# Placing sorted graph edges: prefix counts on VectorE, or on TensorE with masked copies

## The diff under test

- VectorE's scan, product and sums over all bins go. TensorE totals each bin in each column (`pick`, one accumulation over 25 products), VectorE scans these totals along the 416 columns in 25 partitions, and TensorE adds, for each bin, an upper-triangular product (the count of earlier partitions in the column) and a base of the bin and column (`lay`, `base`).
- The 25 results in PSUM are picked into `place` by masked copies (`copy_predicated`), four PSUM banks in turn.
- `cum` is gone; the layout of the memory inside the adjacency matrix changes. GpSimd clears the first quarter of what ScalarE cleared, ScalarE the rest.
- GpSimd makes `lay`, the record heads and the first two batches. The head holds the target node itself, and `target_rows` has 3125 rows in place of 25 * 128, stored in two pieces per bin.
- Batches 2 to 14 are prepared inside the counting loop, every 16 pairs (before: 2 to 15, every 15), one batch between counting and the convolutions (before two), and ten beside the convolutions (before eight).

```diff
-    EARLY, FIRST, EVERY = 2, 8, 15
-    BESIDE = (2, 10, 18), (2, 10, 18), (2, 8)
+    EARLY, FIRST, EVERY = 2, 5, 16
+    BESIDE = (2, 9, 15, 22), (5, 13, 20), (3, 9, 15)
...
@@ sync
-            qv = qtable.rearrange("(t p) c -> p t c", p=P)
+            qv = qtable.rearrange("(t p) c -> p t c", p=BN)
...
-                sp.dma_start(qv[:, i, :], target_of(i)).then_inc(stored, 16)
+                for a, b in node_parts():
+                    sp.dma_start(qv[a:b, i, :], target_of(i)[a:b, :]).then_inc(stored, 16)
...
@@ gpsimd
+            nc.gpsimd.memset(base[:], 0.0).then_inc(pool_made, 1)
+            ch.link(nc.gpsimd.memset(lay[:].rearrange("k b m -> k (b m)").bitcast(F32), 0.0))
+            pool.wait_ge(loaded_const, 64)
+            ch.link(nc.gpsimd.tensor_copy(lay[0:NB, :, :], ident[0:NB, 0:NB].unsqueeze(2).to_broadcast([NB, NB, P])))
+            nc.gpsimd.tensor_scalar(lay[32:Q, :, :], ident[32:Q, 32:Q].unsqueeze(2).to_broadcast([NB, NB, P]), float(PAIR), None,
+                                    ALU.mult).then_inc(laid_out, 1)
+            pool.wait_ge(laid_out, 1)
+            pool.wait_ge(loaded_dst, 48)
+            nc.gpsimd.tensor_copy(hdr[:, :, 0].bitcast(I32), dst_i[:])
+            nc.gpsimd.tensor_copy(ids_f[:], src_i[:])
+            pool.wait_ge(hots_made, 1)
+            ch.link(nc.gpsimd.tensor_scalar(bins_f[:], int_a[:], float(BN), None, ALU.mult))
+            nc.gpsimd.tensor_tensor(hdr[:, :, 1], ids_f[:], bins_f[:], ALU.subtract).then_inc(heads_made, 1)
+            pool.wait_ge(heads_made, 1)
+            nc.gpsimd.memset(words[:, 0:shared_words], 0.0).then_inc(cleared, 1)
+
+            for j in range(EARLY):
+                bf, a = parts_in_ring(j), attr_in[:, j % ASLOTS, :, :]
+                nc.gpsimd.tensor_copy(ring[:, j, :, 0:2].bitcast(I32), hdr[:, j * BATCH:(j + 1) * BATCH, :].bitcast(I32))
+                pool.wait_ge(attr_sem[j % ASLOTS], attr_landed(j))
+                nc.gpsimd.tensor_copy(bf[:, :, 3, :], a)
+                ch.link(nc.gpsimd.tensor_copy(bf[:, :, 0, :], a))
+                ch.link(nc.gpsimd.tensor_tensor(rest[:], a, bf[:, :, 0, :], ALU.subtract))
+                ch.link(nc.gpsimd.tensor_copy(bf[:, :, 1, :], rest[:]))
+                nc.gpsimd.tensor_tensor(bf[:, :, 2, :], rest[:], bf[:, :, 1, :], ALU.subtract).then_inc(early_prepared, 1)
+            pool.wait_ge(early_prepared, EARLY)
             pool.wait_ge(prefilled, 8 * 16)
+            pool.wait_ge(rows_made, 1)
             for j in range(NBATCH):
-                pool.wait_ge(prepared, j + 1)
+                if j >= EARLY:
+                    pool.wait_ge(prepared, j - EARLY + 1)
...
@@ scalar
-            clear(0, head)
+            clear(shared_words, head)
+            act.wait_ge(picked, NB)
+            clear(hot_at, total)
             act.wait_ge(spans_turned, 1)
             act.wait_ge(prefilled, 8 * 16)
-            clear(head, cum_at)
-            act.wait_ge(ranked, 1)
-            clear(cum_at, cum_at + NB * T // 2)
-            act.wait_ge(hot_free, 1)
-            clear(cum_at + NB * T // 2, total).then_inc(diagonal, 1)
+            clear(head, hot_at).then_inc(diagonal, 1)
+            act.wait_ge(cleared, 1)
...
@@ tensor
+            for b in range(NB):
+                pe.wait_ge(hots_made, b + 1)
+                last = nc.tensor.matmul(ps_total, pick[:, NB - 1 - b:2 * NB - 1 - b], hot[:, b, :], start=(b == 0), stop=(b == NB - 1))
+            last.then_inc(totalled, 1)
...
+            for b in range(NB):
+                if b == 2:
+                    pe.wait_ge(ends_kept, 1)
+                if b >= 4:
+                    pe.wait_ge(picked, b - 3)
+                nc.tensor.matmul(ps_place[b % 4][:], upper16[:], hot[:, b, :], start=True, stop=False)
+                if b == 0:
+                    pe.wait_ge(laid_out, 1)
+                    pe.wait_ge(base_made, 1)
+                nc.tensor.matmul(ps_place[b % 4][:], lay[:, b, :], base[:], start=False, stop=True).then_inc(prefixed, 1)
...
-            for b in range(NB):
-                last = nc.tensor.matmul(ps_rank[:], ident16[:], cum[:, b, :], start=(b == 0), stop=(b == NB - 1))
-            last.then_inc(ranked, 1)
...
@@ vector
             for b in range(NB):
-                last = nc.vector.tensor_scalar(hot[:, b, :], src_bin[:], float(b), None, ALU.is_equal)
-            ch.link(last)
+                nc.vector.tensor_scalar(hot[:, b, :], src_bin[:], float(b), None, ALU.is_equal).then_inc(hots_made, 1)
...
-            ch.link(nc.vector.tensor_tensor_scan(cum2, hot2, hot2, 0.0, ALU.add, ALU.max))
...
-            nc.vector.tensor_tensor(cum[:], cum[:], hot[:], ALU.mult).then_inc(picked, 1)
...
+            v.wait_ge(totalled, 1)
+            v.wait_ge(pool_made, 3)
+            ch.link(nc.vector.tensor_tensor_scan(run, ps_total, base[0:NB, :], 0.0, ALU.add, ALU.max))
+            ch.link(nc.vector.tensor_scalar(total_i[:], run[:, T - 1:T], float(PAIR - 1), None, ALU.add))
+            ch.link(nc.vector.tensor_scalar(total_i[:], total_i[:], 8, None, ALU.logical_shift_right))
+            nc.vector.tensor_copy(pairs[:], total_i[:].to_broadcast([NB, P])).then_inc(pairs_made, 1)
+            ch.link(nc.vector.tensor_tensor(run_i, run, ps_total, ALU.subtract))
+            nc.vector.tensor_scalar(run_lo, run_i, PAIR - 1, None, ALU.bitwise_and)
+            ch.link(nc.vector.tensor_scalar(run_hi, run_i, 8, None, ALU.logical_shift_right))
+            nc.vector.tensor_copy(base[0:NB, :], run_lo)
+            v.wait_ge(begun, 1)
+            ch.link(nc.vector.tensor_scalar(begin[:], ps_begin, 1.0, None, ALU.mult))
+            nc.vector.tensor_scalar(base[32:Q, :], run_hi, begin[:, 0:1], None, ALU.add).then_inc(base_made, 1)
...
             for b in range(NB):
-                o = offs[:, b % 2, :]
-                if b < 2:
-                    ch.link(nc.vector.tensor_scalar(o, hot[:, b, :], off[:, b:b + 1], None, ALU.mult))
-                else:
-                    last = nc.vector.scalar_tensor_tensor(o, hot[:, b, :], off[:, b:b + 1], o, ALU.mult, ALU.add)
-                    last.then_inc(summing, 1)
-                    if b > 2:
-                        v.wait_ge(summing, b - 2)
...
+                v.wait_ge(prefixed, b + 1)
+                if b:
+                    v.wait_ge(picked, b)
+                nc.vector.copy_predicated(place[:], hot[:, b, :].bitcast(mybir.dt.uint16), ps_place[b % 4][:]).then_inc(picked, 1)
...
-            prepare()
             ch.link(nc.vector.tensor_scalar(bin_t[:], ps_src, float(DIV), None, ALU.mult))
...
-            prepare()
             wide = v.value_load(flag_i[0:1, 0:1], min_val=0, max_val=1)
             v.wait_ge(diagonal, 2)
+            v.wait_ge(early_prepared, EARLY)
```

More of the change, by code:

```diff
@@ L135, in gnn_kernel @@
     table = nc.dram_tensor("edge_records", [TRASH + P, REC], F32, kind="Internal").ap()
-    qtable = nc.dram_tensor("target_rows", [NB * P, QL], F32, kind="Internal").ap()
+    qtable = nc.dram_tensor("target_rows", [N, QL], F32, kind="Internal").ap()
     ptable = nc.dram_tensor("source_rows", [NB, P, 3 * HW], BF16, kind="Internal").ap()
@@ L214, in front @@
     total = ACOLS // 2
+    rest = mem("attr_rest", [P, BATCH, ED])
     rank_mem = mem.rest()
-    over = 2 * 4 * 2 * PAIR * 2 + 4 * (TT // 8) * REC + 2 * 2 * NB * T + 256
+    Q = 32 + NB
+    over = 4 * 4 * 2 * PAIR + 4 * (TT // 8) * REC + 2 * NB * P + 2 * NB * T + 256
     head = (total * 4 - over) // 128 * 32
+    shared_words = head // 4 // 32 * 32
     tail = Mem(nc, adj_at + head * 4, adj_end)
@@ L221, in front @@
     pad = tail("pad_records", [P, TT // 8, REC])
-    cum_at = (tail.at - adj_at) // 4
-    cum = tail("bin_cum", [P, NB, T], F16)
+    lay = tail("base_layer", [Q, NB, P], F16)
     hot = tail("bin_hot", [P, NB, T], F16)
-    src_i, dst_i, int_a, int_b, place_i, row_hi, row_lo = (
-        rank_mem(n, [P, T], I32) for n in ("src_i", "dst_i", "int_a", "int_b", "place", "place_row", "place_tile"))
+    hot_at = (tail.at - adj_at) // 4 - NB * T // 2
+    src_i, dst_i, int_a, place, row_hi, row_lo = (
+        rank_mem(n, [P, T], I32) for n in ("src_i", "dst_i", "int_a", "place", "place_row", "place_tile"))
     eidx, pad_row = rank_mem("edge_index", [P, T]), rank_mem("padding_row", [P, T])
     src_bin = rank_mem("src_bin", [P, T], F16)
[L229 to L233, removed]
+    upper16, pick = rank_mem("upper16", [P, P], F16), rank_mem("pick_bin", [P, 2 * NB - 1], F16)
+    run, run_i, run_lo, run_hi = eidx[0:NB, :], pad_row[0:NB, :].bitcast(I32), row_lo[0:NB, :], row_hi[0:NB, :]
+    base = rank_mem("tile_base", [Q, T], F16)
+    total_i, pairs, begin = rank_mem("bin_total_i", [NB, 1], I32), rank_mem("bin_pairs", [NB, P]), rank_mem("bin_begin", [NB, 1])
     least, span = rank_mem("pair_least", [RH, 2]), rank_mem("pair_span", [RH, 2])
+    ids_f, bins_f = rank_mem("ids_f", [P, T]), rank_mem("bins_f", [P, T])
     least_b = rank_mem("pair_least_wide", [RH, 2, P])
@@ L237, in front @@
```

(93 more changed lines are left out.)

18 lines of the change are left out of this document (1 added, 17 removed).

## The program it belongs to

```python
h = jnp.maximum(_layernorm(x, axis=-1), 0.0)
x = x + _L0_gnn_ref(h, edge_index, W0, b0, W1, b1, W2, b2)   # three gcn_conv
h = jnp.maximum(_layernorm(x, axis=-1), 0.0)
x = x + _L1_gnn_ref(h, edge_index, edge_attr_16, ...)
# gcn_conv
msg = h[src] * (dinv[src] * dinv[dst])[:, None]
agg = jax.ops.segment_sum(msg, dst, num_segments=n_nodes)
# attention: softmax over the edges of each source node
feat = jnp.concatenate([x[src], edge_weights, x[dst]], axis=1)
h = jax.nn.relu(feat @ W_att1.T + b_att1)
scores = (h @ W_att2.T + b_att2)[:, 0]
m = jax.ops.segment_max(scores, src, num_segments=num_nodes)
e = jnp.exp(scores - m[src])
alpha = e / jax.ops.segment_sum(e, src, num_segments=num_nodes)[src]
msg = jax.ops.segment_sum(alpha[:, None] * lin_x[dst], src, num_segments=num_nodes)
```

## The kernel as it stood

| what | value |
|---|---|
| median of three runs | 1281.28 us |
| the profiled execution, its own time | 1279.29 us |
| span of its profile | 1277.3 us |
| mean granted TensorE clock | 0.78 |
| VectorE busy | 1094.9 us (86%) |
| TensorE matmuls busy | 1010.3 us (79%) |
| GpSimd busy | 870.1 us (68%) |
| ScalarE busy | 829.7 us (65%) |
| gathers of target rows | 464, 962 ns busy each |
| one pair in counting: VectorE's hot rows, addition | 2 x 397 ns, 664 ns |
| 150 to 300 us (counting) | VectorE 141.8 us busy, 224 products |
| 450 to 500 us (convolution) | TensorE 47.1 us busy, VectorE 35.3 us |

### One profiled run, no edit

The page is one execution under the profiler, slowest core; times in us unless marked ns, Lnnn a source line. Parts: engine busy times, 40 slices in busy tenths (PEclk is TensorE's granted clock), DMA queues, the critical chain, the costliest instruction groups (busy, mean ns, idle before and its releaser), DMA issues. The chain is left out here.

```text
span 1277.3 us, 33131 instructions
## 1 busy us (share of the span) xinstructions
PE 1010.3 (79%) x9033; PEld 714.3 (56%) x9033; DVE 1094.9 (86%) x5284; ACT 829.7 (65%) x2576; POOL 870.1 (68%) x909
## 2 busy tenths in 40 slices
PE   1237775777769999999798898988988889988876
PEld 0101110111158889889576676866766667766765
DVE  8979997999956767777589989899799998899956
ACT  5658776687712001023389889799798897898852
POOL 1077777777777777776277777777777777777713
PEclk9856555555558999999679879698599896798855
DMA  9001101011010100022355555555555555555401
GB/s 327 5 21 23 22 19 22 19 23 23 18 28 19 23 19 19 20 60 81 121 145 149 142 143 153 137 150 146 135 149 149 147 145 139 140 149 149 120 16 25
DMA packets 98994, 113.01 MB, mean 88 GB/s; under 512 B 27873, under 2 KB 82940, under 8 KB 98812
## 3 DMA queue, kind: packets, MB, share of 16 engines
q0 software_dynamic: 35584, 56.95, 17.3%
q1 hardware_dynamic: 61436, 45.59, 13.4%
q10 hardware_dynamic: 1792, 8.36, 1.6%
HBM read 89.23 MB, written 21.58 MB: 87 GB/s over the span
## 5 line engine op out<-in xcount | busy, mean ns | idle before, releaser
L1118 POOL DMA_INDIRECT row_ring<-target_rows,rec_ring x464 | 446.6, 962 | 143.5 <-issue 125.6
L428 POOL DMA_INDIRECT edge_records<-record_ring,row_i x416 | 407.8, 980 | 187.6 <-issue 126.2
L363 PE MATMUL ps_counts<-dst_hot,src_hot 128*128 128x500 bf16 x416 | 193.4, 575 | 110.6 <-issue 41.8
L363 PEld LDWEIGHTS ps_counts<-dst_hot,src_hot 128*128 128x128 bf16 x416 | 28.4, 105 | 275.2 <-ACT src_hot L495 190.8
L1213 ACT ACTIVATE by_src<-neg,score 128x128 f32<-128x128 bf16 x464 | 159.9, 392 | 22.7 <-DVE hidden_relu L1282 18.3
L1181 PE MATMUL ps_sum<-row_ring,edge_weight 128*128 128x65 f32 x928 | 173.3, 317 | 0.4
L1205 ACT ACTIVATE turn<-ps_turn 128x512 bf16<-128x512 bf16 x232 | 138.1, 595 | 49.5 <-PE ps_turn L1147 46.9
L1156 PE MATMUL ps_hid<-parts_of_pair,turn 128*128 128x145 bf16 x1392 | 167.7, 251 | 0.1
L790 DVE TENSOR_SCALAR dst_hot<-iota_cols,column_in_window 128x500 bf16<-128x500 f16 x416 | 148.7, 397 | 17.2 <-issue 17.2
L1199 ACT ACTIVATE edge_weight<-by_src,shift 128x128 f32<-128x128 f32 x464 | 157.6, 387 | 0.0
L1265 DVE TENSOR_TENSOR hidden_sum<-ps_hid,row_ring 128x290 f32<-128x290 f32 x232 | 105.0, 453 | 55.4 <-PE ps_hid L1158 41.2
(11 more groups left out here) (255 smaller groups left out, 2143.6 us busy)
## 6 DMA issues: line engine op xcount, KB each, us to landing
parts_of_pair<-source_rows SPq DMA_DIRECT2D x232, 108.8 KB
edge_records<-pad_records ACTq DMA_DIRECT2D x8, 986.0 KB, 12.4
rec_ring<-edge_records SPq DMA_DIRECT2D x58, 136.0 KB
row_ring<-target_rows,rec_ring POOLq DMA_INDIRECT x464
edge_records<-record_ring,row_i POOLq DMA_INDIRECT x416
attr_ring<-in_attr SPq DMA_DIRECT2D x26, 112.0 KB
source_rows<-adjacency SPq DMA_DIRECT2D x25, 108.8 KB
target_rows<-adjacency SPq DMA_DIRECT2D x25, 104.5 KB
```

The lines of the kernel that those rows point to most:

```text
L363: last = nc.tensor.matmul(ps_c[s][:], src_hot[:, s, j, :], dst_hot[:, s, j, :], start=(j == 0), stop=(j == 1))
L428: pool.indirect_dma_start(table[:, :], bass.IndirectOffsetOnAxis(ap=row_i[:, t:t + 1], axis=0), ring[:, j % SLOTS, k, :], None).then_inc(s ...
L1118: pool.indirect_dma_start(rows[:, t, :], None, qtable[:, :], bass.IndirectOffsetOnAxis(ap=rec[:, t, 0:1].bitcast(I32), axis=0)).then_inc(g ...
```

## Forecast, written ahead of the run

The prediction took the start of counting, set by the ordering stage and ScalarE's clearing, as the bound: about 19 us earlier, near 53 us. So 1281.3 - 19 gave 1262 us, range 1254 to 1271.

## On the chip

New time over old: 0.9948, so faster.

The kernel after took 1275.18 us, the median of six runs (1273.73 to 1278.65), beside 1280.92 us for the kernel before (six runs). The ratio is 0.9948, 95% interval 0.9929 to 0.9966: 5.7 us faster, where 19 were forecast and the range ended at 1271. Its profiled execution took 1278.65 us, the slowest of its six, so its span of 1276.8 us hides the gain and is read by stages.

A forecast was written before the change was run, and what follows sets the result against it.

The forecast's parts named there:

- The sign and the idea of the saving: Ordering stage: VectorE's 21.82 us scan, 5.57 us product and 13.03 us of offset sums go; chance of faster 0.95.
- GpSimd's new work "hides": Ordering stage: GpSimd's layers, heads, quarter of the clearing and two batches end near 42 us, at no cost.
- the way to slower that the prediction named: GpSimd's wide layer copies, several times slower than priced, delay counting to about 80 us: 1290 us; chance of slower 0.03.
- A second term: Ordering stage: 50 products coupled to 25 masked copies, each copy 0.57 to 0.65 us; places stand at 38 to 40 us.
- The order of the end: After the last copy: about four ScalarE clears, 10 us, plus identities, 3 us; counting ready near 53 us.
- Ten batches beside the convolutions in place of eight: Convolutions: two more batches prepared beside them may return 1 us of the gain.
- The feared stall of the scatters: Counting: scatters, started 24 us earlier, may lose up to 15 us to batches prepared every 16 pairs.
- a gain of the ordering stage carries through: Scatters still end before the convolutions, and the gather-paced attention stage merely starts sooner, so the 19 us are kept.

## Afterwards

### Why the prediction was wrong in size

**The sign and the idea of the saving were right.** A scan of 21.82 us, a product of 5.57 us and 25 offset sums of 13.03 us did leave the ordering stage. A scan over 416 columns of 1.00 us stands in their place, with 50 products and 25 masked copies behind it.

**The step that failed: GpSimd's new work "hides".** The prediction had the hot rows (VectorE's 25 rows that mark each edge's bin) ready near 12 us, as they had taken 4.52 us before, and let GpSimd's layers and clearing run beside them at no cost. GpSimd was not late: its work ended at 35.3 us, where 42 was forecast, so the way to slower that the prediction named (wide copies that are slow themselves and hold back the places) did not happen. It held VectorE up instead. In the kernel after the hot rows took 25.07 us and were ready at 33 us. That is the main cause of the small gain, and it was shown: with one wait added, so that GpSimd began only when the rows were written, they took 4.51 us, counting started at 62.3 in place of 74.5 us, and the kernel took 1263.03 us, 0.9814 of before (0.9789 to 0.9839), where the change itself had 0.9948 (0.9929 to 0.9966) and, run again, 0.9920 (0.9893 to 0.9947). Some pairs of VectorE and GpSimd instructions exclude one another here: a single row lasted 8379 ns behind a GpSimd operation of 8.39 us. The Trainium skill, page "SBUF — State Buffer", section "Who interferes with whom", says that these two engines share a pair of ports, held for a whole instruction while the other "fully blocks". The traces agree. It adds that a VectorE instruction with two SBUF inputs contends only with a GpSimd instruction that reads SBUF, and that a reduction never contends; the traces agree with that too. GpSimd's clearing (no SBUF input) held VectorE's tensor_scalar rows for 5.7 us and a copy for 4.9, but not the two-input form of the same rows; GpSimd's tensor_scalar, which reads, held both, for 7.5 and 7.8 us; two reductions inside the clearing took 0.67 and 0.69 us, as they do without it.

**A second term was mis-sized: TensorE, not the masked copy, sets the pace.** The copies were priced right (618 ns against 570 to 650), and the prediction let them set the stage's length, 16 to 18 us (from 22 to 38 or 40 us). But each bin needs two products, and at a granted clock of 0.50 (1.2 GHz) in this stretch they start 0.46 us apart: 0.92 us a bin, 22.7 us from the start of the first copy to the end of the last. That is 5 to 7 us more, and it remained when GpSimd was moved. The one row on TensorE that the prediction had, 25 products in 6.30 us, does not show this pace: it mixes two others, as its weight loads show, starts 0.345 us apart at first and 0.18 us later, all at a granted clock of 1.00 by the profile. Timeline of the kernel before, 0 to 80 us:

```profile
45.82 0.15 PEld L563 LDWEIGHTS ps_rank<-bin_cum,ident 128*128 128x128 f16 x1 [0.20 <-issue]
46.16 0.15 PEld L563 LDWEIGHTS ps_rank<-bin_cum,ident 128*128 128x128 f16 x1 [0.19 <-issue]
46.51 2.47 PEld L563 LDWEIGHTS ps_rank<-bin_cum,ident 128*128 128x128 f16 x14 [0.20 <-issue]
```

**The order of the end was right.** From the last copy to counting took 12.7 us (61.8 to 74.5), forecast 13: the rest of the clearing, 9.57 us, then the identities. Together the two misses moved the start of counting from the forecast 53 to 74.5 us, 2.2 us later than before instead of 19 earlier: the first copy began 17 us late (39.1 against 22 us), and the copies took about 5 us longer. With GpSimd moved behind the hot rows counting began at 62.3 us, and the first copy was still 5 us late (27.0), as GpSimd's 8.33 us operation now held a VectorE operation of 0.37 us for 8.04.

**Then where do the measured 5.7 us come from?** In part from a wait that the prediction did not have, in part from the pace of the gathers. Before, the second batch between counting and the convolutions waited 9.73 us for its slot in the ring, past the end of TensorE's degree products. After, this wait is off the path: the convolutions begin at 379.0 in place of 383.1 us although counting started 2.2 us later. Two things remove it, and either is enough. The new schedule of the batches put alone into the kernel before brought the convolutions to 379.1 us and the time to 0.9969 (0.9950 to 0.9988). The change with the old schedule brought them to 379.4 us, as scatters that start at 64.0 in place of 66.2 us, and take 958 in place of 967 ns each, free the slot in time, and it reached 0.9914 (0.9892 to 0.9935), about what the whole change had when it was run again (0.9920). Ten batches beside the convolutions in place of eight gave back about 2 us (246.6 against 244.8 us from their start to the attention part), where 1 was forecast. Of the 4.1 us only 1.4 are left where the attention part first reads records (627.0 before, 625.6 after), since the convolutions last 246.6 us, 243.9 before; at the first gather it is 2.0.

**The rest is pace, and unexplained.** From the first gather to the last took 586.7 us before and 584.1 after (583.5 to 584.7 in all six profiles that have the new ordering stage); with the new schedule alone in the kernel before, run in a later set, it took 591.4. Gathers by the views of the tile `row_ring`, before, after, and the kernel before with the new schedule (min/median/max in ns, first and last start in us):

```profile
L1118 POOL DMA_INDIRECT row_ring<-target_rows,rec_ring x464: 949/953/1095, 629.9 to 1216.6; - x155
L1153 POOL DMA_INDIRECT row_ring<-target_rows,rec_ring x464: 942/946/1101, 627.9 to 1212.0; - x155
L1117 POOL DMA_INDIRECT row_ring<-target_rows,rec_ring x464: 950/957/1105, 627.3 to 1218.7; - x155
```

So this pace gave 2.6 us in the pair of profiles of the first measurement, more than was left of the wait, and 7.4 us between two kernels of one chip (591.4 against 584.0). A gather is 7 ns shorter in the median (946 against 953 ns), and a scatter 9 ns (958 against 967), although its instruction was not changed. Why is open. The new table of target rows (3125 rows in place of 3200) is in all six kernels too and was never tried apart; as the scatters do not touch it, it can't be the whole reason. From the last gather to the end took 60.7 us before, 64.8 in the profile of the change and 55.7 where GpSimd was moved. Nothing of the change acts there; it is taken as scatter between executions, which was not tested.

**The feared stall of the scatters did not matter.** They waited for batches 9 us in all (6.0 and 3.1 us in two kinds), up to 15 were allowed, and GpSimd still stood idle for 24.7 us before the attention part. That a gain of the ordering stage carries through was right as well: with GpSimd moved behind the hot rows, of 12.2 us at the start of counting 9.7 were left at the start of the attention part.

### What to carry to other kernels

Work given to GpSimd is free beside VectorE only if their instructions don't exclude each other: before moving some, look at what VectorE does in that very stretch, above all tensor_scalar, cast, copy and two-input operations, and place long GpSimd operations beside work that they don't hold up. The masked copies, which read PSUM, were such work here: with the 6.02 us clearing beside them they took 616 to 627 ns, 616 to 620 without it. Moving GpSimd behind 4.5 us of VectorE work was worth about 12 us by the times, of which 9.7 are seen at the start of the attention part; that is more than the change itself gained (5.7 us and, run again, 8 to 10). When a stage's end moves, look for the waits downstream that it dissolves or creates; here one of 9.7 us held the convolutions back by 4, and two parts of one change each removed it, so that neither showed its worth in the whole. And follow a gain to the end of the kernel: of these 4 us, 1.4 arrived at the attention part.

### What the runs showed of the hardware

- The exclusion depends on both instructions. Beside a GpSimd memset of 6.02 us VectorE's tensor_scalar and copy stood still and scalar_tensor_tensor with two SBUF inputs ran on; beside a GpSimd tensor_scalar of 8.4 us both stood. It works both ways: a GpSimd copy of 0.24 us took 3.53 us beside VectorE's two-input rows and ended with them.
- A held instruction shows as a long busy one, not as idle time: 0.26 us became 8.4 in the records. A busy VectorE in a profile may be a waiting one; minimum, median and maximum of a group tell.
- Products of 416 f16 columns with two stationary matrices in turn started 0.46 us apart at the lower clock level (granted clock 0.50); between two products the trace has a weight load of 0.10 us, 0.36 us after the end of the last. The 25 products of before, which loaded one and the same matrix each time, started 0.345 us apart at first, beside a granted clock of 1.00 by the profile. What makes the 0.11 us was not tried.
- GpSimd's gathers took 953 ns in the median before and 946 with the new ordering stage (949 in one profile of six), its scatters 967 and 958 (962); with the new batch schedule in the kernel before, run in a later set, 957 and 971. No run tells the cause.
